# Filler products on TensorE, four plain experts, and a new order of the work around the shared expert

### Which function is being tuned?

```python
def quant(x):                      # fp8 with one scale for the whole tensor
    scale = 448.0 / max(abs(x).max(), 1e-12)
    return clip(x * scale, -448, 448).astype(float8_e4m3).astype(float32) / scale

x = x + (einsum('bmk,bkn->bmn', quant(layernorm(x)), quant(context)) + mask)
t = layernorm(x).reshape(1024, 256)
scores = softmax(t @ gate_w.T)     # 16 experts
weights, indices = top_k(scores, 2)
y = 0
for e in range(16):                # inner width 176
    w_e = sum(where(indices == e, weights, 0), axis=-1)
    y = y + ((silu(t @ w1[e].T) * (t @ w3[e].T)) @ w2[e].T) * w_e[:, None]
z = (silu(t @ sw1.T) * (t @ sw3.T)) @ sw2.T   # shared expert, inner width 352
out = x + (y + z).reshape(4, 256, 256)
```

### What was edited?

- `PLAIN` goes from 8 to 4; the order in which weights are loaded and split follows it (experts 4 to 15, then 0 to 3), and so do the numbers of splits per step.
- TensorE computes 10 products on constants after the second amax and 6 after the second attention product; their results are not read.
- In the early stretch VectorE rounds the third batch of x before it adds the second batch's attention, and other pieces change places; adding epsilon to the second norm's variance goes from GpSimd to VectorE.
- Between the shared products VectorE makes eight low halves where it made four; `spill_slots` is cut in two, the second part and `tile_experts` come later, and the second shared down product comes one up product later. ScalarE makes three high halves earlier.
- At the end the exponential of the softmax comes ahead of the last shared batch, and three of the four mixes come ahead of that batch's add.

```diff
--- before.py
+++ after.py
@@ -35,13 +35,12 @@
 XSLOT = 4
 YSLOT = 4
 HRING = 4
-PLAIN = 8
+PLAIN = 4
 
 EXPERTS = tuple(range(PLAIN, E)) + tuple(range(PLAIN))
 SPLITS = tuple(2 * e + h for e in EXPERTS for h in range(2))
-LO_AHEAD = 4
-LO_AT = {-1: 1, **{s: 2 + s % 2 for s in range(PLAIN)}, **{s: 1 for s in range(PLAIN, E - 1)}}
-HI_AT = {**{s: 2 for s in range(PLAIN)}, **{s: 1 for s in range(PLAIN, PLAIN + 4)}}
+LO_AT = {-1: 1, **{s: 3 for s in range(PLAIN)}, **{s: 1 for s in range(PLAIN, E - 1)}}
+HI_AT = {**{s: 2 for s in range(PLAIN)}, **{s: 1 for s in range(PLAIN, E - 2)}}
 LAST_BATCH = SHK * (B - 1)
 
 
@@ -300,7 +299,8 @@
             def root(n):
                 c = slice(2 * (n % B), 2 * (n % B) + 2)
                 pool.wait_ge(var_ready, n + 1)
-                link(g.tensor_scalar(var_eps[:, c], mv[:, c, 1], LN_EPS, None, ALU.add))
+                if n < B:
+                    link(g.tensor_scalar(var_eps[:, c], mv[:, c, 1], LN_EPS, None, ALU.add))
                 g.tensor_scalar(shift[:, c], mv[:, c, 0], -1.0, None, ALU.mult)
                 link(g.tensor_tensor(rstd[:, c], var_eps[:, c], neghalf[:, c], ALU.pow))
                 g.tensor_tensor(shift[:, c], shift[:, c], rstd[:, c], ALU.mult).then_inc(norm_ready, 1)
@@ -352,8 +352,8 @@
                 add_mask(b)
             root(B)
             root(B + 1)
+            root(B + 2)
             pool.wait_ge(blanked, 16)
-            root(B + 2)
             place_batch(0)
             root(B + 3)
             for b in range(1, B):
@@ -446,15 +446,18 @@
             normalise(B + 1)
             keep_xT(2)
             keep_xT(3)
+            split_some(1)
             normalise(B + 2)
             shared_silu(0)
             keep_xT(4)
             keep_xT(5)
+            split_some(1)
             shared_silu(1)
             normalise(B + 3)
             shared_silu(2)
             keep_xT(6)
             keep_xT(7)
+            split_some(1)
             shared_silu(3)
             split_some(1)
             act.wait_ge(chosen_made, B)
@@ -463,7 +466,6 @@
             for n in range(4, LAST_BATCH):
                 shared_silu(n)
                 split_some(2)
-            split_some(2)
 
             def step(s):
                 if exists(s + 2):
@@ -498,10 +500,10 @@
 
             for s in range(-2, MAXT + 1):
                 step(s)
+            act.wait_ge(shifted, 1)
+            a.activation(soft, soft, ACT.Exp).then_inc(exp_made, 1)
             for n in range(LAST_BATCH, SHK * B):
                 shared_silu(n)
-            act.wait_ge(shifted, 1)
-            a.activation(soft, soft, ACT.Exp).then_inc(exp_made, 1)
 
         @block.vector
         def _(dve):
@@ -521,6 +523,10 @@
                 link(last)
                 for i in tiles:
                     last = v.bn_aggr(mv[:, i, :], stats[:, i, :])
+                if n >= B:
+                    link(last)
+                    c = slice(tiles[0], tiles[1] + 1)
+                    last = v.tensor_scalar(var_eps[:, c], mv[:, c, 1], LN_EPS, None, ALU.add)
                 last.then_inc(var_ready, 1)
 
             def magnitude(b):
@@ -610,7 +616,7 @@
                                      picked[:, c, :, :], ALU.mult))
                 v.tensor_reduce(pos[:, c, :], pair_t[:, c, :, :], AX.X, ALU.add).then_inc(slots_made, 1)
 
-            def spill_slots():
+            def overflow_tiles():
                 dve.wait_ge(count_done, 1)
                 link(v.tensor_tensor(more, count.unsqueeze(2).broadcast_to([P, E, NT - 1]),
                                      thr.unsqueeze(1).broadcast_to([P, E, NT - 1]), ALU.is_gt))
@@ -620,6 +626,8 @@
                 link(v.tensor_tensor(spill_end, spill_to, spill_n, ALU.add))
                 link(v.scalar_tensor_tensor(spill_to, spill_to, float(P), first_slot, ALU.mult, ALU.subtract))
                 link(v.tensor_scalar(spill_to, spill_to, NOWHERE + P * (E - 1), None, ALU.add))
+
+            def spill_slots():
                 rest = slice(1, NT)
                 link(v.tensor_tensor(placed[:, rest, :], rank_ps[:, rest, :],
                                      spill_to.unsqueeze(1).broadcast_to([P, NT - 1, E]), ALU.add))
@@ -656,6 +664,7 @@
             def mix(b):
                 tiles = (2 * b, 2 * b + 1)
                 dve.wait_ge(y_loaded[b], 16)
+                dve.wait_ge(z_added, b + 1)
                 for k in range(TOPK):
                     for i in tiles:
                         xi = x1[:, i, :]
@@ -688,44 +697,49 @@
             attend(0)
             attended_moments(0)
             round_ctx(2)
+            round_x(2)
             attend(1)
             attended_moments(1)
-            round_x(2)
             choose(0)
+            attend(2)
+            attended_moments(2)
+            slots(0)
             round_ctx(3)
-            attend(2)
-            slots(0)
-            attended_moments(2)
             round_x(3)
             choose(1)
             attend(3)
+            attended_moments(3)
             slots(1)
-            attended_moments(3)
             shared_mul(0)
             choose(2)
             shared_mul(1)
             slots(2)
             shared_mul(2)
             choose(3)
+            lo = iter(SPLITS)
             slots(3)
             shared_mul(3)
+            split_lo(v, next(lo))
             add_z(0)
-            lo = iter(SPLITS)
             split_lo(v, next(lo))
             shared_mul(4)
+            split_lo(v, next(lo))
             shared_mul(5)
+            split_lo(v, next(lo))
+            overflow_tiles()
             add_z(1)
             split_lo(v, next(lo))
             shared_mul(6)
+            split_lo(v, next(lo))
+            shared_mul(7)
+            split_lo(v, next(lo))
+            shared_mul(8)
             spill_slots()
-            shared_mul(7)
-            tile_experts()
-            shared_mul(8)
             spill_ready()
             link(v.memset(hbuf, 0.0))
             split_lo(v, next(lo))
-            split_lo(v, next(lo))
             add_z(2)
+            tile_experts()
 
             def step(s):
                 if exists(s + 2):
@@ -765,12 +779,15 @@
                 if s == E + 4:
                     dve.wait_ge(logits_kept, 1)
                     soft_shift()
-            for n in range(LAST_BATCH, SHK * B):
-                shared_mul(n)
+            soft_weights()
+            shared_mul(LAST_BATCH)
+            shared_mul(LAST_BATCH + 1)
+            mix(0)
+            shared_mul(LAST_BATCH + 2)
+            mix(1)
+            mix(2)
             add_z(B - 1)
-            soft_weights()
-            for b in range(B):
-                mix(b)
+            mix(B - 1)
 
         @block.tensor
         def _(pe):
@@ -781,6 +798,10 @@
                 mm(am_ps[n - 1][0:1, 0:P], part, ident[:, :], start=True, stop=True).then_inc(amax_row, 1)
                 pe.wait_ge(amax_one, n)
                 mm(am_ps[n - 1][:, P:P + 1], ones_row[0:1, :], (gc, gx)[n - 1], start=True, stop=True).then_inc(amax_all, 1)
+
+            def keep_warm(to, n):
+                for _ in range(n):
+                    mm(to[:, :], ones_bf[:, :], ones_bf[:, :].unsqueeze(1).broadcast_to([P, 4, P]), start=True, stop=True)
 
             def turn_y(i):
                 pe.wait_ge(y_made, i + 1)
@@ -879,9 +900,10 @@
                     amax(1, am_c)
                 turn_y(i)
             amax(2, am_x1)
-
+            keep_warm(bank[4], 10)
             attention(0)
             attention(1)
+            keep_warm(bank[6], 6)
             turn_t(0)
             turn_t(1)
             gate_logits(0)
@@ -911,9 +933,9 @@
             shared_down(0)
             shared_up(4)
             shared_up(5)
-            shared_down(1)
             count_all()
             shared_up(6)
+            shared_down(1)
             shared_up(7)
             shared_up(8)
             shared_down(2)
```

### What does the profiler show before the change?

One profiled execution on the slowest core, in us unless ns is written; L12 is line 12 of the kernel. 1 busy time (PEld: TensorE's weight loads), 2 busy tenths in 40 slices (PEclk: granted clock), 3 DMA queues, 4 the chain that ended last, 5 costly groups with the idle time before them and its releaser, 6 DMA issues.

```text
span 165.4 us, 2731 instructions
## 1 busy us (share of the span) xinstructions
PE 127.0 (77%) x733; PEld 100.7 (61%) x733; DVE 108.0 (65%) x307; ACT 92.4 (56%) x252; POOL 84.7 (51%) x122
## 2 busy tenths in 40 slices
PE   0256140999999979489999999997999999897400
PEld 0123120676768858276565768996999999785300
DVE  1767996995834416975886988885655555412594
ACT  3463694343155354935899898775667676625000
POOL 6789305507777771067737777753444444560000
PEclk9999999999999999999999999999999999999955
DMA  4999999999999943503223243743332210005733
GB/s 153 251 392 406 277 282 318 283 402 398 395 399 402 401 163 93 73 0 100 62 60 102 78 129 107 155 154 95 91 113 74 77 42 0 4 0 192 317 124 129
DMA packets 21359, 30.14 MB, mean 182 GB/s; under 512 B 7288, under 2 KB 15676, under 8 KB 21216
## 3 DMA queue, kind: packets, MB, share of 16 engines
q1 hardware_dynamic: 17328, 24.68, 44.8%
q0 software_dynamic: 4016, 5.29, 12.0%
HBM read 20.43 MB, written 13.33 MB: 204 GB/s over the span
## 4 chain that ended last, share of the span: by engine, by line
PE 49%; DVE 16%; DMA 11%; POOL 9%; issue 7%; ACT 6%; DVEq 0%; POOLq 0%; ACTq 0%
PE bank L972 12%; DMA x<-mask_dram 9%; PE bank L850 7%; PE bank L837 6%; PE bank L960 5%; DVE x L662 4%; PE bank L949 4%; PE bank L985 3%; POOL small L305 3%; ACT w_hi L378 2%; POOL x_slots L314 2%; PE bank L999 2%; DMA x<-x_dram 2%; PE bank L1002 2%; PE bank L1006 1%
## 5 line engine op out<-in xcount | busy, mean ns | idle before, releaser
L332 POOL DMA_INDIRECT y_pairs<-mx,ints x31 | 30.4, 980 | 26.6 <-ACT mx L496 17.7
L972 PE MATMUL bank<-w_hi,xT 128*128 (+1 forms) x92 | 24.0, 342 | 1.1 <-DVE w_hi L227 1.1
L837 PE MATMUL bank<-r,sw 128*128 128x256 f32 (+1 forms) x96 | 24.0, 405 | 0.0
L326 POOL DMA_INDIRECT x_slots<-r,ints x14 | 15.7, 1125 | 12.6 <-DVE r L636 8.6
L224 DVE TENSOR_TENSOR w_lo<-lo_raw,w_hi 128x608 fp32r<-128x608 f32 (+1 forms) x32 | 20.3, 651 | 0.0
L837 PEld LDWEIGHTS bank<-r,sw 128*128 128x128 f32 (+1 forms) x96 | 18.0, 193 | 3.3
L378 ACT ACTIVATE w_hi<-lo_raw 128x608 fp32r<-128x608 f32 (+1 forms) x32 | 18.9, 593 | 0.0
L744 DVE TENSOR_TENSOR q_ctx<-q_ctx,bank 128x176 f32<-128x176 f32 x31 | 10.4, 336 | 12.9 <-ACT q_ctx L480 12.8
L314 POOL DMA_INDIRECT x_slots<-r x16 | 15.9, 997 | 5.3 <-issue 5.3
L480 ACT ACTIVATE q_ctx<-bank 128x176 f32<-128x176 f32 x31 | 9.8, 317 | 12.7 <-PE bank L972 10.6
L399 ACT ACTIVATE r<-x,small 128x256 f32<-128x256 f32 x16 | 8.7, 593 | 14.3 <-POOL small L306 14.3
(11 more groups left out here) (141 smaller groups left out, 292.9 us busy)
## 6 DMA issues: line engine op xcount, KB each, us to landing
lo_raw<-weights_dram SPq DMA_DIRECT2D x16, 480.0 KB, 10.6
x_slots<-lo_raw SPq DMA_DIRECT2D x1, 4144.0 KB, 20.7
xg<-x_slots SPq DMA_DIRECT2D x31, 128.0 KB, 2.1
hi_raw<-weights_dram SPq DMA_DIRECT2D x16, 128.0 KB, 12.2
lo_raw<-y_pairs SPq DMA_DIRECT2D x4, 512.0 KB, 5.0
sw<-shared_dram SPq DMA_DIRECT2D x1, 1088.0 KB, 22.7
x<-x_dram SPq DMA_DIRECT2D x4, 256.0 KB, 3.2
r<-context_dram SPq DMA_DIRECT2D x2, 512.0 KB, 7.1
```

Of the source, the lines that this page charges most:

```text
L326: pool.indirect_dma_start(x_slots, bass.IndirectOffsetOnAxis(ap=spill_i[:, q:q + 1], axis=0), r1[:, i, :], None, bounds_check=MAXT * P - 1 ...
L332: pool.indirect_dma_start(y_dram, bass.IndirectOffsetOnAxis(ap=dest_of[:, j:j + 1], axis=0), yo[:, j % YSLOT, :], None, bounds_check=TOPK ...
L837: last = mm(up_ps[n % 2][0:m, part * S:(part + 1) * S], sw[:, w0:w0 + m], xT_all[:, b, c, :], start=(c == 0), stop=(c == DC - 1))
L972: last = mm(to, half[:, n % 2, c * P:(c + 1) * P], wt[:, bass.ds(e * row + c * UP, UP)], start=(q == 0), stop=(q == 3 * DC - 1))
```

### What were the times without the change?

| What | Before |
|---|---|
| median time of three runs | 168.51 us |
| time of the profiled execution | 167.12 us |
| its span in the trace | 165.4 us |
| TensorE busy | 127.0 us (77%) |
| VectorE busy | 108.0 us (65%) |
| ScalarE busy | 92.4 us (56%) |
| GpSimd busy | 84.7 us (51%) |
| chain that ended last | PE 49%, DVE 16%, DMA 11%, POOL 9%, issue 7%, ACT 6% |

### Faster or slower?

The kernel now needs 2.9% less time.

The changed kernel took 163.95 us, the median of four runs (162.92 to 166.55), against 169.26 us for four runs of the kernel before (167.96 to 170.9). The ratio is 0.971, with a 95% interval of 0.966 to 0.977: faster by 2.9%, or some 4.9 us. The forecast was 8.3 us.

A forecast was written before the change was run, and what follows sets the result against it. TensorE, fed by VectorE and GpSimd, sets the pace to 73 us, then 31 expert tiles at TensorE's step, then VectorE's tail. Gains of 2.5, 2.2, 1.8 and 2 us sum to 8.5 us; predicted 160.2 us, range 156.8 to 164.2.

The forecast's parts named there:

- early stretch: Before the shared down products: filler and VectorE's earlier rounding of x's third batch bring the fourth batch's routing forward, 2.5 us.
- shared expert's stretch: Shared products: wait before the third down product falls from 2.67 to about 1 us, a smaller one is filled; 2.2 us.
- expert tiles: 31 tiles at TensorE's step: four steps go from plain (2.84 us) to split (2.00 us), less ScalarE's splitting; 1.8 us.
- tail: End, on VectorE: three mixes can start near 153 us, before the last shared batch; 2 us.
- the shorter time to the products before 41 us: Early stretch: filler gives eight shared products 1.97 us, as at 43.47 us, instead of 3.76 us; part of 2.5 us.
- case of no gain: Masks hold early stretch, ScalarE split steps at 2.8 us, TensorE's last products double; near 166.5 us; chance within 2%: 0.10.
- second table load: Tail, on ScalarE: stands with the last product and the add between the mixes' early start and the end; no separate size.

### Why was the prediction right in direction and too large?

Faster was right, and 163.95 us lies at the upper edge of the range of 156.8 to 164.2 us. But 8.3 us were forecast and 4.9 measured. The forecast added up four terms: an early stretch, the shared expert's stretch, the expert tiles and the tail. One was right. The other three were sized as if nothing else would take over. What the terms gave is read from one trace of each kernel; those two differ by 2.9 us.

**The main cause of the gain that the runs show is the new order of the shared expert's stretch.** The forecast said 2.2 us: VectorE no longer makes the table of overflow tiles ahead of the last two products that TensorE waits for, and a smaller wait is filled. The trace shows 2.54 us between the first shared down product and the first slot tile, out of 2.9 us for the whole span. TensorE's wait ahead of the third down product fell from 2.67 to 0.92 us, and a wait of 0.92 us ahead of the second went. Put alone into the kernel before, this reordering shortened the same stretch from 21.12 to 18.83 us, and the kernel took 165.52 us against 168.64 us. By ratio that is 1.4% of the 2.9% that the whole change gave.

**The early stretch, forecast at 2.5 us, gave 0.1 us.** The step that failed is that filler, products on constants that only keep TensorE's clock up, should give the shorter time to the products before 41 us. The filler did raise the clock (the attention products at 21.72 and 23.45 us took 0.61 us where they had taken 1.03 us), but it was lost before it could count: the granted clock fell to 0.50 near 24 us, after 0.82 and 1.12 us of idleness, and the eight products at 36.75 us took 3.76 us again. Without any filler the ratio to before was 0.974, the same within its interval as the changed kernel's 0.971. With two and a half times as much filler the clock held to 34 us and fell again behind waits of 0.61 and 0.64 us, which are waits for VectorE and ScalarE. The rounding that VectorE moved forward brought nothing that these two traces show either: the first shared down product started at 51.99 us against 52.07 us.

**The expert tiles, forecast at 1.8 us, gave -0.1 us.** The forecast let four experts go from plain float32 steps of 2.84 us to split steps of 2.00 us, or 2.2 us while ScalarE still splits weights. Those sizes were right, and where steps changed kind the lead did grow, by 2.7 us between tiles 3 and 8. What the forecast left out is GpSimd, whose list holds 14 overflow writes (transfers of tokens to the overflow tiles), eight ahead of the first transfer that scatters a tile's result and six between the next ones. Two things happened there. With three low halves of weights to make in each plain step VectorE had no idle time (6.00 of 6.00 us busy from 76 to 82 us), and the lead fell by 0.7 us in the plain steps; GpSimd's first eight overflow writes took 13.2 us in place of 10.8 us before. ScalarE's copies of the results then ran ahead of the scatters and waited for one of four slots that a scatter must have emptied, and 2.4 us were lost between tiles 8 and 11. With eight slots these waits vanished, the same tiles took 6.74 us in place of 8.11 us (5.76 us before), and the kernel took 161.82 us, a ratio of 0.958 (0.947 to 0.969, against 0.966 to 0.977). So the slots account for 1.4 of the 2.4 us. The other 1.0 us are steps that still carry a split, at a place where the kernel before had none left. With eight plain experts again, and two low halves in each plain step in place of three, the ratio was 0.970 against 0.971: four plain experts with three halves a step were worth nothing.

The Trainium skill says in GPSIMD Engine Reference, section 1, that GpSimd shares its SBUF interfaces with VectorE and meets contention with VectorE's instructions "with two SBUF inputs". The low halves are subtractions of two such inputs, and the trace agrees in part: overflow writes 7 and 8 took 2.12 and 2.54 us beside three halves a step, and 1.25 and 0.97 us beside two. But write 6 took only 1.17 us from 76.92 us on, beside three halves a step too. That the shared interface is the cause was argued from this, not tested by itself.

**The tail, forecast at 2 us, gave 0.4 us.** Three of the four mixes, which add the results to the tokens, did move ahead, but the first of them waits for its results until 150.89 us, and in VectorE's order it stood before the last shared product. TensorE idled 3.48 us, and its last twelve products took 4.51 us at a clock that fell to 0.50, in place of 2.83 us. The step that failed is the price of this: the forecast had it in its case of no gain, and nothing for it in the 2 us. Where the clock stayed up the 2 us did come: in the trace of the changed kernel without its filler TensorE idled 3.32 us in the same place, the twelve products took 2.83 us, and the tail behind the last result took 17.6 us, against 19.1 us in the changed kernel and 19.5 us before. With that product put ahead of the first mix the idle time fell to 0.97 us, the twelve products took 2.83 us, and the tail took 18.0 us; the kernel's ratio of 0.970 does not set it apart from the changed one's.

The second table load that I priced into the tail did come, 1.28 us at 145.41 us, and TensorE waited 0.88 us behind it. The Trainium skill, ScalarE: Activation LUTs, section What ACT_TABLE_LOAD costs, gives 1,283 ns for a load, as here, and 2.66 us with a drain; here the function started 0.01 us behind the load, so the smaller figure holds.

### What carries over to other kernels?

When an engine's work shrinks, follow the buffers that it fills to the engine that empties them: the gain of faster tiles ended in part at four result slots behind GpSimd's list, and four more slots took 1.4 us off three tiles. In a list that runs in order, work that waits for a transfer belongs behind whatever another engine is waiting for, however early its data might come: here that took TensorE's idle time from 3.48 to 0.97 us, though the whole kernel's time did not show it beyond the noise. Filler held the clock only up to waits that stood between it and the work it was meant for, so count those waits first.

### What was not expected of the hardware?

- The trace of before reads a granted clock of 1.00 up to 40 us, though eight products took 3.76 us there and 1.97 us later; with filler the same products at 3.76 us read 0.50. Durations of equal products tell the clock where that column does not.
- The clock falls at other places in other executions. With the shared reordering alone eight products at 49.92 us took 3.17 us, which in the other traces took 1.97 us. In the tail the clock does not follow the idle time alone: the last twelve products took 2.83 us behind 3.32 us of idleness (no filler), 4.51 us behind 3.48 us (changed kernel) and 5.46 us behind 2.73 us (eight slots).
- Two runs of before on one chip, with a mean granted clock of 0.979 and 0.971, had spans of 165.1 and 166.9 us. And in the trace with eight plain experts, whose early stretch is the changed kernel's, the first shared down product started at 50.68 us in place of 51.99 us. That the 2 us that the two traces don't show lie in such differences is likely and not shown.
